# Decay differences of a chunked scan as two products a chunk, y in a bank of its own, and identity products in one chunk

## The chip, the cores and the metric

The program runs on the 8 cores of one Trainium2 chip (two dies of four cores). Each core executes the same instructions; the time is that of the slowest core, in microseconds (us) on the device, as a median of runs. Each core has five engines with a queue each: TensorE (PE, whose weight loads are listed as PEld), VectorE (DVE), ScalarE (ACT), GpSimd (POOL) and SyncE (SP, which here issues DMAs). Engines wait for each other only by semaphores.

## The reference, cut to what matters

The program is a chain of four layers over a residual stream x of shape (8, 512, 128), each with feed-forward parts around a mixing part. The change touches the mixing part of the first layer, a selective state-space scan ("mamba") with 8 heads of 32 features and a state of 16:

```
xBC = silu(conv4(xBC) + conv_b)              # 256 + 16 + 16 channels: x, B, C
dt  = softplus(... + dt_bias);  A = -exp(A_log)
def step(h, inp):                            # over 512 positions
    dA = exp(dt_t * A)                       # one decay per head
    h  = dA * h + dt_t * x_t (outer) B_t
    y_t = h . C_t + D_param * x_t
y = layernorm(y) * ln_gamma + ln_beta;  y = sigmoid(y @ W_gate.T + b_gate) * y
out = concat([silu(z0) * x0, y]) @ W_out.T
```

## The kernel before

Every core computes the first layer for all 8 batches; `mamba_scan` is its scan. A batch of 512 positions is cut into four chunks of 128 (chunk number ci = 4b + c). Within a chunk the recurrence is written as matrices: for head h, E_h[s, t] = exp(cum_h[t] - cum_h[s]) for s <= t and 0 otherwise, where cum is the running sum of dt*A; y is then the product of x*dt with E_h times B_s . C_t, plus a term from the state H carried between chunks.

`rates` and `sums` compute dt, the sums and the weights for all batches before the first chunk. The sums are split into three bfloat16 parts that lie in rows 0, 32 and 64 onwards of `cumT`, 8 heads each, positions along the columns.

What one chunk does, by engine:

- PE, `chunk_front(c+1)`: two transposes of x, one of B, and the product B.C, all into bank `T` (bank 2 or 3 by parity), L1891 to L1893. `chunk_differences(c+1)`: into banks 0 and 1, per bank, the negated row sums (L1901, 512 columns), a mask of large negative numbers through an identity (L1902, 512 columns) and four column sums of 128 columns each (L1905). `chunk_turn(c-1)`: turns y of the chunk before back to positions (L1933). `chunk_back(c)`: the state's part (L1918), the new state (L1919) and eight products per head (L1926); the last wait for the finished y of the chunk before, since they share bank 4 with it. Then `project` of the next batch (L1873), as PROJECTED lays them out: items 0 and 1 in chunk 0, 2 in chunk 1, none in chunk 2, 3 and 4 (the gate's projections) in chunk 3, and 5 and 6 after the front of the next batch's chunk 0.
- ACT: copy of x and B from the bank to `xt` (L2018), the exponential of the differences into `Eb` (L2025), the first tap of the convolution (L2003) and, at the batch's end, four silu of the convolved inputs (L2046 to L2051) and two of the gate (L2057). Exponential and silu lie in different tables, so ACT loads a table twice a batch.
- DVE: `finish` (y into SBUF, L2241 or L2243), `advance` (L2219, L2221), `skip` (L2231), `mix` (Eb times B.C, L2206, read from the PSUM bank), the other taps (L2191), and once a batch `measure` of four chunks of y (L2249, L2252).
- POOL: weights of x (L2077, L2078), fading of the state (L2084), the taps of one feature tile (L2090).

Each queue's order is written out by hand in the functions `one`; loops run over batches b = -1 (rates and first projections) to 7, and chunks inside. The next batch's projections and convolution run beside the scan of the current one.

Of the kernel before, what the change touches and what calls it, by code (L numbers as in the profile page):

```python
# [6 lines left out]
ALU = mybir.AluOpType  # L7
# [6 lines left out]
P = 128  # L14
# [62 lines left out]
def fused_macaron_kernel(nc, x_in, w_in, e_in, s_in, q_in, own_in, out):  # L77


    with ExitStack() as ctx:  # L80
# [11 lines left out]
        def w(name, rows=P):  # L92
# [13 lines left out]
        own = dict(env, NT=TPG, X=sb("own_X", [P, TPG, D]), XN=sb("own_XN", [P, TPG, D]),  # L106
                   XT=sb("own_XT", [P, TPG * P]), MV=sb("own_MV", [P, TPG, 2]))
# [3 lines left out]
        mamba(env)  # L111
        own.update(attention_tiles(own, ctx), WE=sb("WE", [P, E_COLS]), experts_landed=ctx.enter_context(nc.semaphore("experts_landed")))
# [1609 lines left out]
def mamba_scan(env):  # L1722
# [4 lines left out]
    with ExitStack() as ctx:  # L1727
        sb, sem = phase(nc, ctx, "ms")
        sel = sb("sel", [P, MH * P], BF16)
        nsel = sb("nsel", [P, MH * P], BF16)  # L1730
        mask = sb("mask", [P, 4, P], BF16)
# [29 lines left out]
        cs_cleared, cum_cleared, logged = sem("cs_cleared"), sem("cum_cleared"), sem("logged")  # L1761
        weights_ready, rest_copied = sem("weights"), sem("rest_copied")
        slanded = sem("slanded")
# [30 lines left out]
        FIRST_ROWS = 2  # L1794

# [10 lines left out]
        @block.sync  # L1806
        def _(sp):

            sp.wait_ge(x_turned, G)
            sp.dma_start(sel32[:, :], env["s_in"]).then_inc(slanded, 16)  # L1810

        @block.tensor
        def _(pe):
# [33 lines left out]
            def turn_sums():  # L1847

                pe.wait_ge(steps, 14)
                pe.wait_ge(cs_cleared, 1)  # L1850
# [5 lines left out]
            def sums_copied():  # L1856
                pe.wait_ge(prep, 3)
                pe.wait_ge(cum_copied, 1)
                pe.wait_ge(cum_cleared, 1)
# [15 lines left out]

            def chunk_front(b, u, c):

                ci = b * 4 + c
                p = c % 2
# [8 lines left out]
                pe.wait_ge(mixed, ci + 1)  # L1888
                T = banks[2 + p]
# [17 lines left out]

            def chunk_back(b, u, c):
# [13 lines left out]
                pe.wait_ge(y_used, ci + 2)  # L1922
# [608 lines left out]
```

## Time and profile before

| | |
|---|---|
| median of 3 runs | 821.46 us (821.01 to 821.93) |
| profiled execution | 818.15 us, span of its slowest core 816.4 us |
| spans of the cores | 812.6 to 816.4 us |
| PE busy | 639.2 us (78%) |
| DVE busy | 530.0 us (65%) |
| ACT busy | 355.3 us (44%) |
| POOL busy | 206.7 us (25%) |

Busy time is a mean over many stages with different limits; the scan lies between about 95 and 322 us of the span. A line of the timeline is: start in us, length in us, engine, line of the kernel, instruction, output and input tiles, the count of merged instructions, and in brackets how long the engine stood idle before it and what ended that. The lengths of successive instructions of an engine can overlap, since they are pipelined.

### The profile page before, as it was taken

What the parts mean: (1) busy time and instruction counts of PE and PEld (TensorE: products, weight loads), DVE (VectorE), ACT (ScalarE), POOL (GpSimd) and SP (SyncE); (2) the same over time, 40 slices, a digit from 0 to 9 for tenths busy, and PEclk for the clock granted to TensorE, in tenths of its full rate; (3) what the DMA queues carried; (4) which work ended last, traced back from release to release, by engine and by line L of the source; (5) the groups of instructions that cost most, each with busy time, mean ns of one, the idle gap of its engine ahead of it and who ended that gap; (6) DMA issues with size and microseconds to landing.
All of it is one profiled execution on the core that took longest, in us unless ns stands there. A gap on an engine that the chain in (4) does not pass through costs nothing. (4 is left out here: it accounts for less than half of the span.)

```text
span 816.4 us, 10811 instructions; the slowest of 8 cores (812.6 to 816.4 us)
## 1 busy us (share of the span) xinstructions
PE 639.2 (78%) x3615; PEld 382.6 (47%) x3649; DVE 530.0 (65%) x1447; ACT 355.3 (44%) x590; POOL 206.7 (25%) x289
## 2 busy tenths in 40 slices
PE   0899677999999996999799796898495524677975
PEld 0786354545544453677687362222253312443443
DVE  5466884778777777353497568882676767647623
ACT  1454346676666663332354332267231243132451
POOL 0300223434334442344662141000011302200000
PEclk9999777999999998899899796699697656578998
DMA  9100000000000000000300000200000000002000
GB/s 264 61 1 1 0 26 1 1 1 2 1 1 2 1 1 1 1 2 1 104 1 0 0 1 20 50 2 1 0 1 1 0 0 1 0 6 63 3 1 13
DMA packets 5727, 13.06 MB, mean 16 GB/s; under 512 B 1352, under 2 KB 4264, under 8 KB 5288
## 3 DMA queue, kind: packets, MB, share of 16 engines
q1 hardware_dynamic: 5240, 9.38, 4.0%
q10 hardware_dynamic: 432, 2.99, 1.1%
q8 instruction: 29, 0.48, 0.3%
q14 instruction: 26, 0.21, 0.1%
HBM read 9.25 MB, written 0.26 MB: 12 GB/s over the span
## 5 line engine op out<-in xcount | busy, mean ns | idle before, releaser
L1623 DVE TENSOR_REDUCE a_mx<-PS 128x1 f32<-128x512 f32 (+3 forms) x128 | 67.6, 583 | 21.0 <-PE PS L1453 12.6
L1563 ACT ACTIVATE a_Pb<-PS 128x1024 f32<-128x1024 f32 (+3 forms) x64 | 52.8, 866 | 58.4 <-PE PS L1488 29.6
L1873 PE MATMUL PS<-XT,W 128*128 128x512 f32 (+1 forms) x112 | 61.6, 662 | 0.0
L458 ACT ACTIVATE r_gates<-PS,W 128x256 f32<-128x256 f32 x96 | 41.0, 475 | 46.8 <-PE PS L415 44.7
L2206 DVE TENSOR_TENSOR XN<-XN,PS 128x1024 f32<-128x1024 f32 x32 | 38.7, 1211 | 20.6 <-ACT ms_xt L2018 18.0
L409 PE MATMUL PS<-XT,W 128*128 128x256 f32 x192 | 49.6, 396 | 1.6 <-DMA own_slot<-own 1.6
L415 PE MATMUL PS<-r_c,W 128*128 128x256 f32 x192 | 47.8, 386 | 0.0
L1451 PE MATMUL PS<-Ks,Qs 128*128 128x512 bf16 (+3 forms) x120 | 42.0, 394 | 6.5 <-DVE a_mx L1623 4.0
L2025 ACT ACTIVATE XN<-PS 128x1024 f32<-128x1024 f32 x32 | 33.0, 1030 | 24.8 <-PE PS L1905 24.7
L409 PEld LDWEIGHTS PS<-XT,W 128*128 128x128 f32 x192 | 37.9, 199 | 7.7 <-DMA own_slot<-own 2.0
L415 PEld LDWEIGHTS PS<-r_c,W 128*128 128x128 f32 x192 | 36.7, 196 | 4.8
L319 DVE SCALAR_TENSOR_TENSOR X<-PS,X 128x512 f32<-128x512 f32 x16 | 11.0, 690 | 42.2 <-PE PS L304 38.7
L1486 PE MATMUL PS<-Qs,Ks 128*128 128x512 bf16 (+3 forms) x123 | 33.9, 351 | 5.5 <-DMA Qs<-a_mT 3.6
L2077 POOL TENSOR_TENSOR ms_xw<-ms_xt,mb_ws 128x256 f32<-128x256 f32 x32 | 19.7, 615 | 66.3 <-ACT ms_xt L2018 66.3
L526 DVE TENSOR_TENSOR r_tmp<-r_gates,r_c 128x256 f32<-128x256 f32 x32 | 17.7, 552 | 29.0 <-ACT r_gates L458 28.5
L2191 DVE SCALAR_TENSOR_TENSOR ms_acc<-PS,W,ms_acc 48x511 f32<-48x511 f32 (+5 forms) x48 | 35.3, 736 | 1.0
L289 PE MATMUL PS<-W,own_XN 128*128 128x128 f32 x28 | 9.4, 468 | 32.0 <-DVE own_XN L261 27.3
L1451 PEld LDWEIGHTS PS<-Ks,Qs 128*128 128x128 bf16 x128 | 12.4, 102 | 41.2 <-DVE a_mx L1623 31.3
L396 PE MATMUL PS<-W,XN 128*128 128x128 f32 x64 | 11.2, 311 | 26.1 <-DVE XN L367 26.1
L2415 PE MATMUL PS<-mo_nT,W 128*128 128x512 f32 x64 | 31.0, 630 | 0.1
L2380 POOL TENSOR_TENSOR mo_gy<-mo_gt,mo_nT 128x512 f32<-128x512 f32 x16 | 20.4, 1273 | 39.0 <-ACT mo_gt L2362 39.0
L1502 PE MATMUL PS<-a_Pb,Va 128*32 128x512 f32 (+3 forms) x256 | 29.0, 525 | 0.4 <-ACT a_Pb L1563 0.4
(407 smaller groups left out, 1569.5 us busy)
## 6 DMA issues: line engine op xcount, KB each, us to landing
W<-w ACTq DMA_DIRECT2D x1, 1900.0 KB, 17.2
W<-w SPq DMA_DIRECT2D x1, 1900.0 KB, 21.1
WE<-e SPq DMA_DIRECT2D x1, 1536.0 KB, 7.5
X<-x SPq DMA_DIRECT2D x2, 512.0 KB, 9.0
X<-x ACTq DMA_DIRECT2D x2, 512.0 KB, 9.2
Qs<-a_qparts SPq DMA_DIRECT2D x12, 80.0 KB
Ks<-a_kparts SPq DMA_DIRECT2D x12, 80.0 KB
r_w_raw<-q SPq DMA_DIRECT2D x1, 560.0 KB, 7.9
```

Source lines behind the costliest of these rows:

```text
L409: pe.matmul(banks[3 * h_ + k][:, 0:HALF], w(wx), rows, start=True, stop=False)
L415: pe.matmul(banks[3 * h_ + k][:, 0:HALF], w(u), c[:, h_, :], start=False, stop=True).then_inc(sums_ready, 1)
L458: act.activation(gates[:, h_, k, :], banks[3 * h_ + k][:, 0:HALF], fn, bias=w(b)).then_inc(gate_ready, 1)
L1451: mm = pe.matmul(bank[:, 0:cols], Qs[:, h, qt * P:(qt + 1) * P], Ks[:, h, 0:cols], start=True, stop=not causal)
L1486: mm = pe.matmul(bank[:, q0:N], Ks[:, h, kt * P:(kt + 1) * P], Qs[:, h, q0:N], start=True, stop=not causal)
L1563: act.activation(Pb[:, kt % 2, 2 * pair:2 * pair + 2, q0:N], PS[:, 2 * pair:2 * pair + 2, q0:N], ACT.Exp).then_inc(exped, 1)
L1623: take(kind, n, lambda bank: dve.tensor_reduce(mx[:, g % 2, qt * JH + j:qt * JH + j + 1], bank[:, 0:cols], AX_X, ALU.max))
L1873: pe.matmul(banks[6 + (7 * v + k) % 2][0:rows, :], env["W"][:, a:a + rows], XT[:, bass.ds(b * N, N)], start=True, stop=True).then_inc(p1_f ...
L2025: act.activation(Eb[:, ci % 2, :, :].rearrange("p (q h) t -> p q (h t)", q=2), PS[:, 0:2, :], ACT.Exp).then_inc(decay, 1)
L2191: dve.scalar_tensor_tensor(acc[0:rows, i, j:N], bank[0:rows, 0:N - j], w("convw", rows)[:, i * DCONV + 3 - j:i * DCONV + 4 - j], acc[0:row ...
L2206: dve.tensor_tensor(Eb[:, p, :, :], Eb[:, p, :, :], bcs, ALU.mult).then_inc(mixed, 1)
L2415: mm = pe.matmul(banks[2 + m], env["W"][:, a:a + P], nT[:, u, k, :], start=(k == 0), stop=(k == 1))
```

## The change

The row sums and column sums of a chunk now come out of one product per bank: ones lie beside the sums in rows 8 to 15, 40 to 47 and 72 to 79 of `cumT`, and the moving operand `steps_of` holds the negated selectors in the sums' rows and, in the rows of the ones, the sums themselves on a block diagonal. These diagonals are written by DMAs on SP's queue, eight for every two chunks, into one of two slots. The mask product goes; instead DVE multiplies B.C by a triangle (`triangle`, one 128x128 product), and `mix` takes the minimum of the exponential and 1 ahead of its product. B.C and the turned x use bank 2 alone, y of a chunk goes to bank 3 of its own, `measure` moves one chunk earlier, and in chunk 2, which has no projection, PE runs six identity products whose result nobody reads. The tiles of the later stages are allocated after the scan.

```
-        sel = sb("sel", [P, MH * P], BF16)
-        nsel = sb("nsel", [P, MH * P], BF16)
-        mask = sb("mask", [P, 4, P], BF16)
+        steps_of = sb("steps_of", [96, 2, 2, MH * P], BF16)
+        bct = sb("bct", [P, 2, P])
...
+            sp.wait_ge(prep, 1)
+            slots = steps_of[:, :, :, :].rearrange("p u c k -> p (u c) k")
+            sp.dma_start(slots[:, 1:4, :], slots[:, 0:1, :].to_broadcast([96, 3, MH * P])).then_inc(spread, 16)
+            sp.wait_ge(spread, 16)
+            for q in range(NT // 2):
+                if q < 4:
+                    sp.wait_ge(cum_copied, 1)
+                else:
+                    sp.wait_ge(rest_copied, q // 4)
+                if q >= 2:
+                    sp.wait_ge(diff, 2 * q - 2)
+                for h in range(MH):
+                    sp.dma_start(steps_of[MH + h:96:32, q % 2, :, h * P:(h + 1) * P],
+                                 cumT[h:96:32, 2 * q * P:(2 * q + 2) * P].rearrange("p (c t) -> p c t", c=2)).then_inc(diagonal[q % 2], 16)
...
             def turn_sums():
-                pe.wait_ge(cs_cleared, 1)
+                pe.wait_ge(ones_set, 3)
...
             def sums_copied():
-                pe.wait_ge(prep, 3)
                 pe.wait_ge(cum_copied, 1)
-                pe.wait_ge(cum_cleared, 1)
...
+            def keep_busy(b, v):
+                pe.wait_ge(p1_act, b * 5 + 3)
+                for _ in range(FILL):                      # FILL = 6
+                    pe.matmul(banks[6 + (7 * v + 4) % 2][:, 0:P], w("ident"), w("ident"), start=True, stop=True)
...
             def chunk_front(b, u, c):
-                pe.wait_ge(mixed, ci + 1)
-                T = banks[2 + p]
+                pe.wait_ge(triangled, ci)
+                T = banks[2]
...
             def chunk_differences(ci):
+                q2 = ci // 2
+                if ci % 2 == 0:
+                    pe.wait_ge(diagonal[q2 % 2], 16 * MH * (q2 // 2 + 1))
                 pe.wait_ge(decay, ci + 1)
-                cum = cumT[:, bass.ds(ci * P, P)]
+                cum = cumT[0:96, bass.ds(ci * P, P)]
                 for q in range(2):
-                    pe.matmul(banks[q], cum, nsel[:, q * 512:(q + 1) * 512], start=True, stop=False)
-                    pe.matmul(banks[q], idb[:, :], mask[:, :, :].rearrange("p a b -> p (a b)"), start=False, stop=False)
-                    for h in range(4):
-                        k = 4 * q + h
-                        mm = pe.matmul(banks[q][:, h * P:(h + 1) * P], sel[:, k * P:(k + 1) * P], cum, start=False, stop=(h == 3))
+                    mm = pe.matmul(banks[q], cum, steps_of[:, q2 % 2, ci % 2, q * 512:(q + 1) * 512], start=True, stop=True)
                 mm.then_inc(diff, 1)
...
             def chunk_back(b, u, c):
-                pe.wait_ge(y_used, ci + 2)
+                pe.wait_ge(skipped, ci * 2)
...
             def chunk_turn(ci):
                 pe.wait_ge(skipped, (ci + 1) * 2)
+                pe.wait_ge(y_used, ci + 2)
-                    mm = pe.transpose(banks[4][:, DI + m * P:DI + (m + 1) * P], yT[:, m * P:(m + 1) * P], w("ident"))
+                    mm = pe.transpose(banks[3][:, m * P:(m + 1) * P], yT[:, m * P:(m + 1) * P], w("ident"))
...
             def one(b, u, scan, proj):                     # PE
+                        if scan and not PROJECTED[c]:
+                            keep_busy(b + 1, v)
...
             def rates():                                   # POOL
-                pool.memset(cumT[96:P, :], 0.0).then_inc(cum_cleared, 1)
...
             def rates():                                   # DVE
-                dve.tensor_copy(mask[:, :, :], w("negT").unsqueeze(1).to_broadcast([P, 4, P])).then_inc(prep, 1)
                 dve.memset(cs, 0.0).then_inc(cs_cleared, 1)
+                dve.wait_ge(cs_cleared, 1)
+                for part in range(3):
+                    dve.memset(cs[:, :, 32 * part + MH:32 * part + 2 * MH], 1.0).then_inc(ones_set, 1)
...
             def select_rows():
-                dve.tensor_copy(sel[:, :], sel32[:, :]).then_inc(prep, 1)
-                dve.tensor_scalar(nsel[:, :], sel32[:, :], -1.0, None, ALU.mult).then_inc(prep, 1)
+                dve.tensor_scalar(steps_of[:, 0, 0, :], sel32[0:96, :], -1.0, None, ALU.mult).then_inc(prep, 1)
...
+            def triangle(ci):
+                p = ci % 2
+                dve.wait_ge(xt_ready, ci + 1)
+                dve.tensor_tensor(bct[:, p, :], banks[2][:, DI + 16:DI + 16 + P], w("tri"), ALU.mult).then_inc(triangled, 1)
...
             def mix(b, c):
+                triangle(ci)
                 dve.wait_ge(decay, ci + 2)
-                bcs = banks[2 + p][:, DI + 16:DI + 16 + P].unsqueeze(1).to_broadcast([P, MH, P])
-                dve.wait_ge(xt_ready, ci + 1)
-                dve.tensor_tensor(Eb[:, p, :, :], Eb[:, p, :, :], bcs, ALU.mult).then_inc(mixed, 1)
+                dve.wait_ge(triangled, ci + 1)
+                dve.scalar_tensor_tensor(Eb[:, p, :, :], Eb[:, p, :, :], 1.0, bct[:, p, :].unsqueeze(1).to_broadcast([P, MH, P]),
+                                         ALU.min, ALU.mult).then_inc(mixed, 1)
...
             def one(b, u, scan, proj):                     # DVE
-                    if scan and c == TPG - 1:
-                        measure(max(b * 4 - 1, 0), TPG if b else TPG - 1)
+                    if scan and c == TPG - 2:
+                        measure(max(b * 4 - 2, 0), TPG if b else TPG - 2)
...
-            measure(G * TPG - 1, 1)
+            measure(G * TPG - 2, 2)
```

## Rows read from the trace of the kernel before

**Rows 1.** Windows, one batch: length, then busy time and count by engine, clock

```profile
189.60:213.30 23.70, 22.37 (x167) 11.71 (x170) 18.38 (x40) 15.43 (x23) 9.91 (x14) 1.00 0.00 1
```

**Rows 2.** Timeline of DVE, one batch: the mixes and two waits

```profile
189.62 1.22 DVE L2206 TENSOR_TENSOR XN<-XN,PS 128x1024 f32<-128x1024 f32 x1 [0.37 <-ACT XN L2025]
...
194.16 0.42 DVE L2219 TENSOR_TENSOR ms_t<-PS,mb_ecum 128x256 f32<-128x256 f32 x1 [0.54 <-PE PS L1919]
...
195.34 1.20 DVE L2206 TENSOR_TENSOR XN<-XN,PS 128x1024 f32<-128x1024 f32 x1
...
199.15 0.42 DVE L2219 TENSOR_TENSOR ms_t<-PS,mb_ecum 128x256 f32<-128x256 f32 x1 [0.73 <-PE PS L1919]
...
200.34 1.20 DVE L2206 TENSOR_TENSOR XN<-XN,PS 128x1024 f32<-128x1024 f32 x1
...
207.37 1.22 DVE L2206 TENSOR_TENSOR XN<-XN,PS 128x1024 f32<-128x1024 f32 x1 [1.43 <-ACT ms_xt L2018]
...
213.30 1.22 DVE L2206 TENSOR_TENSOR XN<-XN,PS 128x1024 f32<-128x1024 f32 x1 [0.38 <-ACT XN L2025]
```

**Rows 3.** Timeline of PE, chunk 1: differences, turn, state

```profile
191.25 0.39 PE L1901 MATMUL PS<-ms_nsel,mb_cumT 128*128 128x512 bf16 x1
...
192.57 0.39 PE L1933 MATMUL PS<-W,ms_yT 128*128 128x128 f32 x2
...
192.89 0.69 PE L1918 MATMUL PS<-ms_H,ms_CT 16*128 16x256 f32 x2
```

**Rows 4.** Timeline of ACT and PE, from one batch to the next

```profile
202.11 1.28 ACT L2046 ACT_TABLE_LOAD   x1
...
203.47 1.98 PE L1873 MATMUL PS<-XT,W 128*128 128x512 f32 x4
...
205.25 0.61 ACT L2051 ACTIVATE ms_xc<-ms_acc 128x512 f32<-128x512 f32 x1
...
205.92 0.44 PE L1891 MATMUL PS<-W,ms_xc 128*128 128x128 f32 x2 [0.47 <-ACT ms_xc L2051]
...
208.59 0.38 PE L1891 MATMUL PS<-W,ms_xc 128*128 128x128 f32 x2
...
210.95 1.28 ACT L2025 ACT_TABLE_LOAD   x1 [1.06 <-PE PS L1905]
```

**Rows 5.** Instructions of three lines of DVE: min/median/max ns, first and last start, forms

```profile
L2280 DVE TENSOR_TENSOR mb_mlp<-XN,PS x16: 680/686/689, 136.9 to 304.5; 128x512 f32<-128x512 f32 x16
...
L2219 DVE TENSOR_TENSOR ms_t<-PS,mb_ecum x24: 424/425/426, 146.8 to 317.9; 128x256 f32<-128x256 f32 x24
...
L1028 DVE SCALAR_TENSOR_TENSOR r_w_t<-r_w_v,r_w_magic x1: 1319/1319/1319, 67.3 to 67.3; 128x1120 f32<-128x1120 f32 x1
```

**Rows 6.** Timeline of PE after the scan: products of 128 columns

```profile
334.34 1.95 PE L304 MATMUL PS<-W,mo_ml 128*128 128x128 f32 x16
```

**Rows 7.** SP's issues of DMAs, and a product that waits for one

```profile
L1374 SPq DMA_DIRECT2D Qs<-a_qparts x24: 587/589/668, 501.7 to 745.7; - x24
...
110.49 0.33 SPq L1810 DMA_DIRECT2D XN<-s  x1
...
519.94 0.78 SPq L1388 DMA_DIRECT2D Qs<-a_mT  x1
...
522.08 1.03 PE L1486 MATMUL PS<-Qs,Ks 128*128 128x512 bf16 x2 [0.90 <-DMA Qs<-a_mT]
```

**Rows 8.** Timeline of ACT ahead of the first chunk

```profile
124.92 1.02 ACT L1989 ACTIVATE mb_cumT<-PS 96x1024 bf16<-96x1024 bf16 x1
...
128.82 1.02 ACT L2025 ACTIVATE XN<-PS 128x1024 f32<-128x1024 f32 x1 [2.87 <-PE PS L1905]
```

**Rows 9.** A window without PE work (columns as rows 1), and a wait

```profile
113.00:118.00 5.00, 0.04 (x1) 0.00 (x0) 3.44 (x9) 3.13 (x4) 0.00 (x0) 0.57 0.03 12
...
72.60 1.13 PE L425 MATMUL PS<-XT,W 128*128 128x512 f32 x2 [1.82 <-DVE r_c L529]
```

**Rows 10.** Timeline of DVE, the last measure of four chunks

```profile
319.13 1.38 DVE L2249 BATCH_NORM_STATS2 ms_st<-mb_Y 128x6 f32<-128x256 f32 x4
```

More of the change, by code:

```diff
@@ L105, in fused_macaron_kernel @@
         load_inputs(env, x_in, w_in, own_in)
+        tgate_rnn(env, "r0", weights=True)
+        mamba(env)
         own = dict(env, NT=TPG, X=sb("own_X", [P, TPG, D]), XN=sb("own_XN", [P, TPG, D]),
                    XT=sb("own_XT", [P, TPG * P]), MV=sb("own_MV", [P, TPG, 2]))
-        tgate_rnn(env, "r0", weights=True)
-        mamba(env)
         own.update(attention_tiles(own, ctx), WE=sb("WE", [P, E_COLS]), experts_landed=ctx.enter_context(nc.semaphore("experts_landed")))
@@ L1760, in mamba_scan @@
         raw, steps, act_done, cum_sums, cum_turned, cum_copied = (sem(n) for n in ("raw", "steps", "act_done", "cum_sums", "cum_turned", "cum_copied"))
-        cs_cleared, cum_cleared, logged = sem("cs_cleared"), sem("cum_cleared"), sem("logged")
+        cs_cleared, ones_set, logged = sem("cs_cleared"), sem("ones_set"), sem("logged")
         weights_ready, rest_copied = sem("weights"), sem("rest_copied")
+        spread, diagonal = sem("spread"), [sem(f"diagonal{i}") for i in range(2)]
+        triangled = sem("triangled")
         slanded = sem("slanded")
@@ L1794, in mamba_scan @@
         FIRST_ROWS = 2
+        FILL = 6
         TAPPED = [((0, 1), (0, 2), (0, 3)), ((1, 1), (1, 2)), ((1, 3),), ()]
@@ L1874, in project @@
                           start=True, stop=True).then_inc(p1_full, 1)
+            def keep_busy(b, v):
+                pe.wait_ge(p1_act, b * 5 + 3)
+                for _ in range(FILL):
+                    pe.matmul(banks[6 + (7 * v + 4) % 2][:, 0:P], w("ident"), w("ident"), start=True, stop=True)
             def chunk_front(b, u, c):
                 ci = b * 4 + c
-                p = c % 2
                 cols = slice(c * P, (c + 1) * P)
@@ L1982, in decays @@
                 act.activation(ry, rt, ACT.Exp).then_inc(act_done, 1)
-                act.wait_ge(prep, 3)
+                act.wait_ge(prep, 1)
             def copy_sums():
@@ L2017, in chunk_inputs @@
                     act.wait_ge(intra, ci - 1)
-                act.activation(xt[:, p, :], banks[2 + p][:, 0:DI + 16], ACT.Copy).then_inc(xt_ready, 1)
+                act.activation(xt[:, p, :], banks[2][:, 0:DI + 16], ACT.Copy).then_inc(xt_ready, 1)
             def chunk_decay(ci):
@@ L2096, in rates @@
                     normalise(pool, g * TPG + TPG - 1).then_inc(pool_normed, 1)
-                pool.wait_ge(pool_normed, G)
-                pool.memset(cumT[96:P, :], 0.0).then_inc(cum_cleared, 1)
-                pool.wait_ge(cum_cleared, 1)
             def one(b, u, scan, proj):
@@ L2236, in finish @@
                 b, c = divmod(ci, TPG)
-                own = banks[4][:, DI:2 * DI]
+                own = banks[3][:, 0:DI]
                 dve.wait_ge(y_sums, ci + 1)
```

## Prediction

> **What bounds the kernel now.** I read the windows first. In one batch of the scan PE is busy 22.37 of 23.70 us and DVE 18.38, at the full granted clock [rows 1]: PE is the fuller engine, but an engine this full can still be waited for by the other, so the order within the batch decides. The instants of the decay products on DVE ("mix", L2206) show it [rows 2]: from chunk 1 to 2 is 5.72 us, to 3 5.00, to chunk 0 of the next batch 7.03, and to its chunk 1 5.93. That is 23.68 us for a batch, and seven such turns make up the scan. Inside the pieces DVE stands 0.54 and 0.73 us until PE's state product has ended [rows 2]; PE got there late because six passes of differences, 191.25 to 192.57, stand ahead of the turn and the state product [rows 3]. At the batch's end ACT's silu chain holds PE, and PE holds ACT: table load at 202.11, front of chunk 0 at 205.92, chunk 0's mix at 207.37, and the next table load only at 210.95 [rows 2, 4]. So the scan is a loop through all three engines; a cheaper PE step pays only where it is the late one.
>
> **The change, part by part.** My clock t is zero where chunk 0's mix starts now (207.37); lines are those of before. Four pieces follow.
>
> *Differences.* Six passes took 1.32 us, 0.22 each; two remain, so 0.88 us leave PE's queue in each chunk [rows 3]. 96 rows instead of 128 I price at nothing: L1918's product of 16 rows and 256 columns, 0.69 us for its two instructions [rows 3], is no shorter per column than a full one of 512 columns, 1.13 for two [rows 9].
>
> *Triangle and mix.* New on DVE is a 128x128 product from PSUM. 512 columns took 0.686 us and 256 took 0.425 [rows 5], so 128 take about 0.29; with the wait of mix on it, 0.35 us a chunk (bounds 0.29 and 0.42). Mix itself becomes a three-operand form, both inputs in SBUF: 1120 columns took 1.319 us [rows 5], so 1024 take 1.22, which is today's 1.22 [rows 2]: nothing gained. [...]
>
> *Piece chunk 0 to 1* (was 5.93). PE ends its projections and starts front(1) at 1.22 as today (208.59), since the triangle of chunk 0, which front(1) now waits for because bank 2 is single, is over by 0.35. The table load came 2.36 us after that start [rows 4]; with four passes fewer it comes 1.49 after, at 2.71, and mix(1) stands 2.35 behind it: 5.06. The removed wait on the finished y (PE waited for it ahead of the eight products) is hidden in this. From the new start of mix(0) at 0.35 the piece is 4.71.
>
> *Chunk 1 to 2* (5.72) and *2 to 3* (5.00). DVE's two waits go, less 0.07 that a dependent start keeps, and the triangle comes in: 5.72 - 0.47 + 0.35 = 5.60; 5.00 - 0.65 + 0.35 = 4.70. From here DVE has no gap: mix(1) 5.06, mix(2) 10.66, mix(3) 15.36. PE now waits some 0.9 us for triangle(2) ahead of front(3).
>
> *Chunk 3 to 0* (7.03). Two moves meet here. The measure of four chunks (1.38 for the statistics, 0.4 for the aggregates and their wait [rows 10]) is put ahead of the last tap: mix 1.13, measure 1.8, tap 0.75, so the tap ends at 19.1. The first of the two gate projections that stay in this chunk needs that tap (same bank), and waits for it from about 17.5; the two take 1.9 us (203.47 now [rows 4]) and end at 21.0; front(0) follows. From front to mix was 1.45 [rows 2, 4], so the triangle starts at 22.45, and mix at 22.80: piece 7.44. On the other side, six identity products stand ahead of the next differences. Sixteen float32 instructions of this shape ran in 1.95 us [rows 6], 0.12 each; a product is two, so the six take 1.4. Then differences at 15.2, exponential 15.9 to 16.9, and the silu chain of 3.75 (205.86 less 202.11 [rows 4]) ends at 20.6: 0.4 before the projections do. The fill is covered by the projections with 0.4 us to spare; beyond that it costs its full length.
>
> New batch: 4.71 + 5.60 + 4.70 + 7.44 = 22.45, gain **1.2 us**; over seven turns **-8.4**. The bounds of the triangle (0.06 on four) and of dependent starts (0.1 on five) give 0.5 to 1.9 a batch, -3.5 to -13.3.
>
> *Start.* The selectors' diagonals are now written by SP: eight DMAs for a pair of chunks, the first eight only after the sums are copied to SBUF, which ends at 125.94 [rows 8]. The broadcast before them is issued as soon as DVE has negated the selectors, ahead of the whole chain of sums; I take it as landed by then. A strided SBUF copy of this kind held SP's queue 0.589 us [rows 7]; eight with 0.04 between are 5.0. One such copy issued at 519.94 for 0.78 freed PE at 522.08 [rows 7], 1.4 us after its issue. So 125.94 + 5.0 + 1.4 = 132.3; two passes at 1.2 GHz and their end about 1.0, as I let the clock be down after the wait; exponential of chunk 0 at 133.3, where it was at 128.82 [rows 8]. The silu chain is queued behind it on ACT and front(0) behind that; projections 3 and 4 wait on PE too, with room. Cost **+4.5**; at 0.33 an issue (plain rows [rows 7]) +2.4, at 0.78 +6.0. The mask copy, the second selector cast and POOL's memset go; I price them at nothing, because DVE then waits for PE's rates and POOL for ACT's shifted copies. [...] In the steady batches SP is free after diff(1) at about 2.0, issues until 7.6, data at 9.1, needed at 15.2: hidden by 6 us.
>
> *End.* The last batch has no taps. Mix(1) is 0.87 earlier, but the single bank makes front wait for the triangle, and the gain is not added to. The measure of four chunks, which today covers the turn of the last chunk [rows 10], comes before it, so turn and finish (0.7) are bare, and two chunks instead of one are measured behind them (0.5): 1.2 - 0.7 = **+0.5** (bounds 0 and 1.2).
>
> Sum: -8.4 + 4.5 + 0.5 = **-3.4 us** against the profiled execution (818.15, a span of 816.4 and 1.75 around it), which lies 0.4% under the median 821.46; I put the difference on the median: **818.1**. A difference of 0.2%, 1.6 us, is about what the runs can tell.
>
> **Rivals.**
> *The start is cheap* (issue nearer 0.33, or the clock comes back sooner than the 1.2 GHz I let it have at the first front): -8.4 + 1 + 0.5 = -6.9, 814.6. For it, SP's plain issues are short; against it, the strided copies [rows 7].
> *The batch gives nearly nothing*: triangle, front and copy serialise behind one bank, and the new waits leave 0.5 a batch: -3.5 + 5.0 = +1.5, 821 to 823. For it, PE and DVE are coupled four times a batch and each 0.1 counts 28 times; against it, the two waits that must go [rows 2].
> *The fill is on the path* (slower). Place: PE, chunk 2, ahead of the next batch's differences. If the weight loads are not hidden, an instruction costs about 0.3 and the fill 3.6: front(0) goes to 22.9, the batch to 24.3, 0.6 longer than now, +4 over the turns, +9 in all, 830. It decides from 0.18 an instruction (2.2 us), where the gain is eaten. Against it, the sixteen [rows 6]; a half clock would do the same.
> *The clock falls.* It fell to 1.2 GHz in 113 to 118, where PE had 0.04 us of work and the granted clock is 0.57 [rows 9], but 1.82 us of waiting at 72.60 left the two products after it at 1.13 us together [rows 9], full speed. My longest wait is 1.6 (for the tap). Were that stretch lost each batch, some 4 us of projections and fronts would double: +25, 843.
> *More gain*, 1.8 a batch: -12.6 + 5.0 = -7.6, 813.9.
>
> **How the numbers follow.** Forecast case 0.50 (815.5 to 820.5), cheap start 0.17, more gain 0.06, little gain 0.16, fill on the path 0.07, clock 0.04. Faster by over 0.2% takes the first three less the forecast's upper edge: 0.64. Same: the edge and half of little gain, 0.17. Slower: the rest, 0.19. The range leaves out the last two and part of the gain's tail: 812.5 to 823.5.
>
> **What would show it.** Differences of 0.4 us on PE; mix(1) 4.7 after mix(0); no DVE idle until the last tap; PE waiting before front(3) and before projection 3; a batch of 22.5 us; the first exponential of the scan near 133; eight SP issues of 0.6 in a row; granted clock 1.00 in the scan. Wrong if the fill exceeds 1.8 us, if the batch is still over 23.2, or if the clock row of the scan shows under 0.95.

## The result and the profile after

The changed kernel takes **836.32 us** (median of 4 runs, 833.6 to 839.39) against 821.24 us in the same set of runs: a ratio of 1.0185, 95% interval 1.0136 to 1.0234. It is 15 us slower where 818.1 was forecast. The profiled execution took 833.6 us. In some executions the cores of one die run at a lower clock and longer (one of e16: 872.7 to 880.4 us at 0.76 to 0.77, the other die 808.8 to 814.0 at 0.87 to 0.88); those are left out, which leaves too few of e1 and e10 for an interval, so their profiled executions stand instead.

The cores no longer run alike. Cores of the changed kernel: span and mean granted clock.

```profile
core 0: 831.8 us, clock 0.860
...
core 4: 821.0 us, clock 0.865
```

The scan is read by its turns: from the start of a batch's first silu (L2070; L2046 before) to that of the next, in the timeline of ACT. Lengths of the seven turns, in us:

| kernel, core | first silu | turns 1 to 7 |
|---|---|---|
| before, 0 | 131.07 | 24.9, then 23.7 six times |
| after, 0 | 136.10 | 23.6, 22.8, 27.9, 23.4, 28.2, 23.1, 27.8 |
| after, 4 | 135.34 | 23.6, 24.3, 23.9, 23.9, 25.5, 22.3, 23.4 |

A silu stands in the middle of a batch's end, so a turn whose first silu is held up looks short. Batches counted from mix of chunk 0 to mix of the next chunk 0, the second to the seventh:

| kernel, core | batches 2 to 7, from mix to mix |
|---|---|
| before, 0 | 23.7 five times, then 24.0 |
| after, 0 | 25.7, 25.6, 25.7, 25.6, 25.7, 25.5 |
| after, 4 | 23.9, 23.9, 23.9, 25.5, 23.4, 23.4 |

Core 0 carries the loss: 812.9 us before, 831.8 now. Of these 18.9 us the first mix is 5.4 late, the seven batches are 10.6 longer (177.7 against 167.0), from the last mix of a chunk 0 to the last aggregate are 20.1 us instead of 19.3, and 2.1 lie in the stages behind, which the prediction's sum did not hold. The first products there run at a granted clock of 0.50 for some 8.9 us behind the last aggregate, where it was some 6.9; whether that is all of the 2.1 stays open. On core 4 the seven batches are only 0.9 longer than before.

Why one turn is 22.3 and another 28 shows in the granted clock. Windows of the changed kernel (columns as [rows 1]), first of core 0 over a batch's end, then of core 4 over the two batches of 23.39 us.

```profile
180.00:185.00 5.00, 2.75 (x23) 1.31 (x22) 4.65 (x12) 4.38 (x6) 2.59 (x2) 0.86 0.01 1
185.00:190.00 5.00, 5.00 (x10) 2.24 (x9) 1.39 (x5) 1.92 (x4) 0.19 (x1) 0.50 0.01 3
190.00:195.00 5.00, 5.00 (x20) 2.24 (x19) 2.78 (x5) 0.68 (x2) 2.37 (x3) 0.62 0.00 0
```

```profile
260.86:284.25 23.39, 20.43 (x141) 10.80 (x140) 20.36 (x43) 15.50 (x22) 11.67 (x15) 1.00 0.01 2
284.25:307.64 23.39, 20.44 (x141) 10.80 (x140) 20.36 (x43) 15.50 (x22) 11.68 (x15) 1.00 0.01 3
```

[rows 1] had 22.37 us of PE work in 23.70; these batches of core 4 have 20.43 in 23.39. So with the clock at 1.00 throughout, the changed kernel gains only 0.3 us a batch of the 1.2 that were forecast. The silu turn of 22.3 on that core follows a fall and is no measure of it. The mixes of the first of these batches:

```profile
260.86 1.34 DVE L2234 SCALAR_TENSOR_TENSOR XN<-XN,ms_bct 128x1024 f32<-128x1024 f32 x1
...
275.92 2.31 DVE L2234 SCALAR_TENSOR_TENSOR XN<-XN,ms_bct 128x1024 f32<-128x1024 f32 x1
...
284.25 1.34 DVE L2234 SCALAR_TENSOR_TENSOR XN<-XN,ms_bct 128x1024 f32<-128x1024 f32 x1
```

Mix of chunk 3 takes 2.31 us, and the piece from it to the next chunk 0 is 8.33 us where 7.44 was put, at full clock. On core 0 the clock is at 0.50 just where PE is the late engine. Timeline of the changed kernel, core 0, the end of a batch.

```profile
179.48 2.31 DVE L2234 SCALAR_TENSOR_TENSOR XN<-XN,ms_bct 128x1024 f32<-128x1024 f32 x1
179.62 1.08 POOL L2114 TENSOR_TENSOR ms_acc<-ms_acc,XN 128x510 f32<-128x510 f32 x1
...
180.84 1.89 POOL L2114 TENSOR_TENSOR ms_acc<-ms_acc,ms_shifted 128x509 f32<-128x509 f32 x1
181.71 1.39 DVE L2278 BATCH_NORM_STATS2 ms_st<-mb_Y 128x6 f32<-128x256 f32 x4
181.93 0.64 PE L1947 MATMUL PS<-XN,ms_xdt 128*32 128x128 f32 x16 [0.56 <-DVE XN L2234]
...
183.43 0.71 DVE L2213 SCALAR_TENSOR_TENSOR ms_acc<-PS,W,ms_acc 128x509 f32<-128x509 f32 x1
184.26 3.78 PE L1889 MATMUL PS<-XT,W 128*128 128x512 f32 x4 [1.68 <-DVEq L2218]
...
189.23 3.78 PE L1889 MATMUL PS<-XT,W 128*128 128x512 f32 x4
189.76 0.29 DVE L2224 TENSOR_TENSOR ms_bct<-PS,W 128x128 f32<-128x128 f32 x1 [3.62 <-ACT ms_xt L2042]
```

PE waits 0.56 us for mix and 1.68 for the last tap, which stands behind the measure. The two pairs of projections, 1.98 us each in [rows 4], then take 3.78 each, and DVE stands 3.62 us. Mix of chunk 3 takes 2.31 us instead of 1.20 [rows 2], beside GpSimd's two tap additions.

On core 4 the clock falls elsewhere: in chunk 2, in the products that follow PE's wait for the triangle ahead of the front of chunk 3 (0.50 from 201 to 203 us). The six identity products after that wait, then those of a turn that kept its clock (1.00 from 268 to 284); the wait for the tap that follows in that turn left the clock up as well.

```profile
197.90 0.44 PE L1913 MATMUL PS<-W,ms_xc 128*128 128x128 f32 x2 [0.70 <-DVE ms_bct L2224]
...
201.95 2.35 PE L1897 MATMUL PS<-W 128*128 128x128 f32 x12
...
271.19 0.44 PE L1913 MATMUL PS<-W,ms_xc 128*128 128x128 f32 x2 [0.70 <-DVE ms_bct L2224]
...
274.39 1.60 PE L1897 MATMUL PS<-W 128*128 128x128 f32 x12
...
280.71 1.98 PE L1889 MATMUL PS<-XT,W 128*128 128x512 f32 x4 [1.68 <-DVEq L2218]
```

So a wait doesn't bring the clock down each time. Behind two places it falls in many turns: (a) the wait for the triangle ahead of the front of chunk 3, and (b) the waits for mix and tap at the batch's end. Waits of PE on core 0 (us in total, times, longest):

```profile
PE PS L1889 <- DVEq L2218: 11.0, 7, 1.7
PE PS L1913 <- DVE ms_bct L2224: 7.3, 9, 1.1
PE PS L1947 <- DVE XN L2234: 3.8, 7, 0.7
```

The start, core 0: the copy of the sums, SP's issues, the first differences and the first exponential; [rows 8], of another core, had the copy at 124.92 and the exponential at 128.82. From the copy to the first silu every core now takes 11.7 us, where five took 6.2 to 6.4 and three 5.0.

```profile
124.44 1.02 ACT L2013 ACTIVATE mb_cumT<-PS 96x1024 bf16<-96x1024 bf16 x1
125.54 12.06 SPq L1827 DMA_DIRECT2D ms_steps_of<-mb_cumT  x16
132.72 1.01 PE L1926 MATMUL PS<-ms_steps_of,mb_cumT 96*128 96x512 bf16 x2 [7.39 <-issue]
133.77 1.02 ACT L2049 ACTIVATE XN<-PS 128x1024 f32<-128x1024 f32 x1 [8.31 <-PE PS L1926]
```

### The profile page after: what moved, and what is told of

Read it like the earlier page. It is cut to its first block and busy times, and to the rows that moved or that the text cites. A ratio compares the mean times of both kernels' runs of the same rounds, so it can differ in the third digit from the quotient of the medians.

```text
span 831.8 us, 10580 instructions; the slowest of 8 cores (821.0 to 831.8 us)
## 1 busy us (share of the span) xinstructions
PE 635.9 (76%) x3396; PEld 379.0 (46%) x3413; DVE 542.0 (65%) x1480; ACT 355.6 (43%) x590; POOL 215.9 (26%) x288
## 5 line engine op out<-in xcount | busy, mean ns | idle before, releaser
L1889 PE MATMUL PS<-XT,W 128*128 128x512 f32 (+1 forms) x112 | 72.2, 765 | 11.0 <-DVEq L2218 11.0
L2234 DVE SCALAR_TENSOR_TENSOR XN<-XN,ms_bct 128x1024 f32<-128x1024 f32 x32 | 47.6, 1487 | 4.9 <-ACT XN L2049 2.2
L1889 PEld LDWEIGHTS PS<-XT,W 128*128 128x128 f32 (+1 forms) x112 | 21.5, 221 | 37.1 <-issue 22.7
L1947 PE MATMUL PS<-XN,ms_xdt 128*32 128x128 f32 x512 | 29.6, 280 | 3.8 <-DVE XN L2234 3.8
## 6 DMA issues: line engine op xcount, KB each, us to landing
W<-w SPq DMA_DIRECT2D x1, 1900.0 KB, 21.4
```

What stands on the lines that cost most here:

```text
L1889: pe.matmul(banks[6 + (7 * v + k) % 2][0:rows, :], env["W"][:, a:a + rows], XT[:, bass.ds(b * N, N)], start=True, stop=True).then_inc(p1_f ...
L2234: dve.scalar_tensor_tensor(Eb[:, p, :, :], Eb[:, p, :, :], 1.0, bct[:, p, :].unsqueeze(1).to_broadcast([P, MH, P]), ALU.min, ALU.mult).the ...
```

## The experiments

Two theories to begin with. *Clock*: the passes were taken from an engine that now waits in places, and its granted clock falls. *Order*: measure, the slowed mix and the one bank lengthen the loop whatever the clock. The batches of 23.39 us already show a part of *order*; the expectations, which take 22.3 us for a turn at full clock, were written without them. Turn lengths below are those of turns 2 to 7 over all eight cores, from silu to silu, unless a core or a batch from mix to mix is named; one turn of each run is 0.3 to 0.6 us longer on all cores (22.64 beside 22.31) and is not counted apart.

**e1.** `measure` in its old place behind the last tap.

```
-                    if scan and c == TPG - 2:
-                        measure(max(b * 4 - 2, 0), TPG if b else TPG - 2)
+                    if scan and c == TPG - 1:
+                        measure(max(b * 4 - 1, 0), TPG if b else TPG - 1)
```

> The statistics of four chunks go back behind the last tap of the batch. Theory 'clock' (the time was lost because TensorE, with a third of its passes gone, waits long enough in places that its granted clock falls to half; with the clock up a turn takes 22.3 us, with it down 23.4 to 28): the wait of 1.7 us for the tap goes and with it the turns of 28 us, but the fall ahead of the six identity products stays: turns of 23.4 to 23.9, clock of the scan 0.93, 825 to 830 us. Theory 'order' (the loop is longer because the measure and the slowed mix stand ahead of the tap, clock or not): the tap comes 1.8 us earlier, projection 3 doesn't wait, every turn is about 1.7 us shorter than in the changed kernel, 822 to 825 us.

Measured: profiled execution 826.22 us. No turn of 25 us and more is left; 23.9 on most cores, and 22.3 in two turns of cores 1 and 7 in which the clock held, though mix took 2.31 to 2.33 there. PE no longer waits for the tap, and the falls of place (b) are gone though no work was added, as *clock* said. But *order* has its part: at full clock a batch from mix to mix is 22.3 us with the measure behind the tap (core 1) and 23.39 with it ahead (core 4 above).

**e2.** GpSimd's last taps wait for mix.

```
                         for j in ((), (1,), (2, 3), ())[c]:
+                            if scan and j == 2:
+                                pool.wait_ge(mixed, b * 4 + 6)
                             later_tap(b + 1, j)
```

> GpSimd's two last tap additions of a batch wait until the decay products (mix) of chunk 3 are done. Mix of chunk 3 should be 1.22 us again instead of 2.0 to 2.4. Theory 'order': tap and projection 3 come 1.0 us earlier in each of seven turns, 836 less 7 is 829 us. Theory 'clock': mix is shorter all the same, but the turns keep lengths of 23.4 to 28 by where the clock falls; the time follows the clock row and not the mix, 828 to 838 us, with the granted clock of the scan no higher than 0.93.

Measured: 828.7 us, 1.009 (1.006 to 1.012); turns of 23.9 on every core. All mixes of the changed kernel, then of e2 (min/median/max ns):

```profile
L2234 DVE SCALAR_TENSOR_TENSOR XN<-XN,ms_bct x32: 1224/1226/2459, 140.6 to 331.6; 128x1024 f32<-128x1024 f32 x32
```

```profile
L2236 DVE SCALAR_TENSOR_TENSOR XN<-XN,ms_bct x32: 1224/1226/1411, 143.4 to 324.2; 128x1024 f32<-128x1024 f32 x32
```

The collision is real and goes. The time alone suits both theories. Each turn from the second on has a fall behind place (a), so this run doesn't show what the collision costs at full clock; e13 does.

**e3.** Six more identity products ahead of the gate projections of chunk 3.

```
+                        if scan and c == TPG - 1:
+                            keep_busy(b + 1, v, AHEAD)         # AHEAD = 6
                         for k in PROJECTED[c]:
                             project(b + 1, v, k)
```

> Six more identity products (1.44 us at full clock) stand ahead of the two gate projections of chunk 3, where TensorE waited 1.1 to 1.7 us for the last tap. Theory 'clock': TensorE is busy over the wait, the clock no longer falls at the batch's turn, the turns of 28 us go, and those of 23.4 to 23.9 with a fall ahead of the first six stay: 824 to 829 us. Theory 'order': nothing changes, as the tap is as late as before, and the products may even hold the projections up by 0.2: 836 to 838 us.

Measured: 829.19 us, 1.0098 (1.0061 to 1.0135). Work that nobody needs made the kernel faster by 7 us; the turns of 28 are gone, lengths from 22.3 to 25.6 stay. On core 2 the clock holds from the second batch to the end of the seventh:

```profile
161.00:302.00 141.00, 131.98 (x928) 73.62 (x928) 122.07 (x257) 93.83 (x133) 71.15 (x85) 1.00 0.01 2
```

Still each of its batches takes 23.4 us from mix to mix, with 2.0 to 2.3 us for mix of chunk 3: with the measure ahead of the tap, full clock alone doesn't bring 22.3.

**e4.** The passes put back: each product of the differences three times.

```
-                for q in range(2):
+                for q in (0, 1) * 3:
                     mm = pe.matmul(banks[q], cum, steps_of...
```

> Each of the two products of the differences is issued three times, so TensorE has as many passes of 512 columns as the kernel before (the work removed is put back, everything else of the change stays). Theory 'clock': the granted clock is 1.00 over the whole scan as in the kernel before, no turn is over 24.5 us, and the kernel is faster than the changed one although it does more: 824 to 832 us. Theory 'order': 0.88 us more stand in TensorE's queue in each of 28 chunks, half of them on the path: 845 to 860 us.

Measured: 845.16 us, 1.029 (1.025 to 1.033); nearly all turns 25.10. One window of core 3:

```profile
190.00:215.00 25.00, 23.57 (x157) 12.34 (x157) 20.59 (x43) 15.17 (x23) 11.66 (x14) 1.00 0.01 2
```

Each theory has half: the clock is back at 1.00, as *clock* said, and the time is that of *order*. With the rest of the order alike, the passes are worth 25.10 - 23.39 = 1.7 us a batch at full clock, half of their four times 0.88: 0.86 in the piece from chunk 0 to 1, but 0.06 from chunk 3 to 0 (8.39 against 8.33), where PE waits for the late tap all the same (8.7 us in seven waits, core 5). The change removed real work from the path; its other parts give back 1.4 us of it at full clock (25.10 against 23.66).

**e5.** Differences ahead of the front within a batch.

```
-                    if scan and c < TPG - 1:
-                        chunk_front(b, u, c + 1)
                     if scan and c < TPG - 1 or proj and c == TPG - 1:
                         chunk_differences(b * 4 + c + 1)
+                    if scan and c < TPG - 1:
+                        chunk_front(b, u, c + 1)
```

> Inside a batch the two products of the differences go ahead of the front instead of behind it, so TensorE does them while it would wait for the triangle. Theory 'lull' (the clock falls 2.5 us after TensorE's wait of 0.7 us ahead of the front of chunk 2, because of that wait): the wait shrinks to 0.3 us, the fall in the identity products goes, turns are 22.3 us where they were 23.9: 820 to 828 us, as far as the wait for the tap still costs some turns of 28 us. Theory 'load' (the whole stretch carries too little TensorE work since the passes went, whatever the place of a wait): the falls stay, 832 to 838 us. If the order alone matters: 7 turns by 0 to 0.4 us, 833 to 837 us.

Measured: 838.71 us, 1.0221 (1.020 to 1.024); turns of 22.8 to 28.2. The time is nearer to *load*, but *lull* is right on place (a): the wait there, which stands ahead of the front of chunk 3 and not of chunk 2 as the text has it, shrank (7.3 us in all to 3.9 on core 0), and its falls went though no work was added. Those of place (b) now come on every core.

**e6.** As e5, and chunk 2's differences issued twice.

```
-                for q in range(2):
+                for q in (0, 1) * n:                       # n = 2 for chunk 2, else 1
```

> As e5, and in the chunk where TensorE waits ahead of the front of chunk 2 the two products are issued twice, which fills the wait (0.44 us of repeated work a batch). Theory 'lull': no fall in the identity products in any turn; those turns are 22.3 to 22.5 us: 816 to 826 us, faster than e5. Theory 'load': 0.44 us in 22 of work changes little: falls stay, 832 to 838 us.

Measured: 848.34 us, 1.0328 (1.0308 to 1.0347), which neither theory gave. The edit meant to hold the clock made it worse, and the timeline of core 1 says how:

```profile
214.18 0.65 PE L1947 MATMUL PS<-XN,ms_xdt 128*32 128x128 f32 x16 [1.22 <-DVE XN L2234]
216.51 3.78 PE L1889 MATMUL PS<-XT,W 128*128 128x512 f32 x4 [1.68 <-DVEq L2218]
```

The wait of place (a) shrank (7.3 us in all to 0.9) and the six identity products run at full clock; PE then waits 1.22 and 1.68 us at place (b), where mix took 2.57 us, and the clock falls in that second wait: turns of 24.4 to 28.4 on this core.

**e7.** e1 and e2 together, and four of the first eight diagonals issued by ScalarE.

```
-                for h in range(MH):                        # SP
+                for h in range(MH if q else MH // 2):
...
+                act.wait_ge(spread, 16)
+                act.wait_ge(cum_copied, 1)
+                for h in range(MH // 2, MH):
+                    act.dma_start(steps_of[MH + h:96:32, 0, :, ...], cumT[h:96:32, 0:2 * P]...)
```

> Measure behind the tap (as e1), GpSimd's last two taps behind mix (as e2), and four of the first eight diagonals issued from ScalarE's queue beside SyncE's four. Both theories of the turns: 23.9 us with the clock fallen, 21.2 to 22.3 us where it isn't. The start: first exponential of the scan about 2.4 us earlier, near 131.4 where it was at 133.8, as four issues of 0.6 us leave the chain; if the copies' landing and not their issue sets the time, no earlier than 133. Time 819 to 825 us; over 826 if the start gains nothing.

Measured: 825.68 us, 1.005 (1.0033 to 1.0067). Turns of 23.9, but 22.3 on core 7 in all turns after the first and in some of cores 2, 3, 5 and 6. The start on core 0:

```profile
126.69 1.02 ACT L2013 ACTIVATE mb_cumT<-PS 96x1024 bf16<-96x1024 bf16 x1
127.80 3.98 ACTq L2017 DMA_DIRECT2D ms_steps_of<-mb_cumT  x4
134.15 1.02 ACT L2054 ACTIVATE XN<-PS 128x1024 f32<-128x1024 f32 x1 [6.44 <-PE PS L1926]
```

From copy to exponential 7.46 us instead of 9.33: 1.9 gained of the 2.4 expected, since an issue on ScalarE's queue takes 1.00 us.

**e8.** No fill.

```
-        FILL = 6
+        FILL = 0
```

> The six identity products of chunk 2 are left out, nothing else. Theory 'clock': with 1.44 us less of TensorE's work the clock falls as often or oftener, and the projections and fronts run at half speed: turns of 24 to 28 us, 834 to 845 us. Theory 'order': the fill was on the path of the differences and the silu chain, or cost nothing: turns 0 to 1.4 us shorter, 826 to 836 us.

Measured: 853.09 us, 1.0355 (1.0315 to 1.0395), worse than either theory said; turns of 27 us on most cores. The clock is at 0.50 from the batch's end on (core 4):

```profile
190.00:195.00 5.00, 3.71 (x5) 1.54 (x6) 2.83 (x11) 1.75 (x3) 0.00 (x0) 0.50 0.02 3
195.00:200.00 5.00, 5.00 (x11) 2.27 (x10) 2.23 (x3) 0.99 (x2) 2.17 (x2) 0.50 0.00 0
```

**e9.** e7 with the six products moved into chunk 3.

```
+                        if scan and c == TPG - 1:
+                            keep_busy(b + 1, v)
                         for k in PROJECTED[c]:
                             project(b + 1, v, k)
-                        if scan and not PROJECTED[c]:
-                            keep_busy(b + 1, v)
```

> The three edits of e7, and the six identity products moved from chunk 2 (ahead of the next batch's differences) into chunk 3, ahead of the two gate projections. At full clock a turn of e7 is 22.3 us and TensorE waits 1.2 us for the silu chain ahead of front 0; the exponential of the next chunk 0 and the silu chain come 1.44 us earlier without the products in front, so a turn is 21.1 us. Theory 'place' (the products were on the path at full clock): turns with a clock of 1.00 are 21.0 to 21.3 us. Theory 'load': with the products gone from the stretch in which the clock falls, it falls as often or oftener, turns of 23 to 28 us. If the clock holds: 808 to 813 us; if it falls: 825 to 845 us.

Measured: 817.3 us, 0.9968 (0.9946 to 0.999). Most turns 21.4 to 21.95 at a clock of 1.00, a few with falls up to 24.1. So the six were on the path at full clock, by 0.4 to 0.9 us a turn (22.3 less 21.95 and 21.4) and not 1.2.

For e10 to e16 a helper runs n identity products into bank 0 once its last reader is done:

```
+            def fill_wait(ci, n):
+                pe.wait_ge(decay, ci)
+                for _ in range(n):
+                    pe.matmul(banks[0][:, 0:P], w("ident"), w("ident"), start=True, stop=True)
```

**e10.** e7 with three products ahead of the front of chunk 2.

```
+                    if scan and proj and c == 1:
+                        fill_wait(b * 4 + c + 2, 3)
                     if scan and c < TPG - 1:
                         chunk_front(b, u, c + 1)
```

> The three edits of e7, and three identity products (0.72 us) where TensorE waits 0.70 us for the triangle ahead of the front of chunk 2. Theory 'lull' (that wait, 2.5 us ahead of the fall, brings it on): no turn of 23.9 us is left, 22.3 to 22.4 us on every core, granted clock 1.00 over the scan: 812 to 816 us. Theory 'load': the fall moves or stays, turns of 23 to 24 us on most cores, 818 to 826 us.

Measured: profiled execution 817.8 us; every turn from the second on is 22.3 on every core, at a clock of 1.00. The text puts the wait at the front of chunk 2; it is at that of chunk 3. The products stand one chunk earlier and make PE 0.66 us later (191.25 to 191.91 on core 0), so that it doesn't come to wait. PE's waits for the triangle, 7.3 us nine times above:

```profile
PE PS L1919 <- DVE ms_bct L2239: 2.6, 3, 1.1
```

**e11.** The diffs of e9 and e10 together.

> e9 and e10 together: the six products in chunk 3 and three in the wait ahead of the front of chunk 2. If filling that wait holds the clock and the six were on the path: turns of 21.1 us at a clock of 1.00, 805 to 811 us. If the six are needed where they were: falls, turns of 23 us and more, 820 to 840 us.

Measured: 818.55 us, 0.9956 (0.9932 to 0.998); turns of 22.0, no fall, but 0.9 us longer than expected; the time lies between the two answers.

**e12.** e10 and four products ahead of front 0.

```
                 if proj:
+                    if scan:
+                        fill_wait(b * 4 + 6, 4)
                     chunk_front(b + 1, v, 0)
```

> e10, and four identity products (0.96 us) also in the wait for the silu chain ahead of front 0; TensorE then has work nearly everywhere in the batch. Theory 'lull' or 'load' alike: if too little work is the cause, the granted clock is 1.00 over the whole scan on every core and every turn 22.3 to 22.5 us: 812 to 817 us. If the clock still falls, the cause is not a lack of work, and 820 us or more.

Measured: 818.19 us, 0.9961 (0.994 to 0.9982), 1 us over what was expected; all turns 22.3, clock 1.00, as e10.

**e13.** The changed kernel with e10's three products alone (the diff of e10).

> The changed kernel with one edit: three identity products (0.72 us) ahead of the front of chunk 2, as in e10, which make TensorE so much later that it doesn't wait 0.70 us for the triangle ahead of the front of chunk 3. If that wait alone brings the clock down, all turns are 22.3 us and the time is 818 to 822 us. If the wait of 1.7 us for the tap brings it down by itself, turns of 25 to 28 us stay: 828 to 838 us.

Measured: 826.34 us, 1.007 (1.0044 to 1.0097), between the two answers. Turns of 22.3 to 22.45 beside ones of 23.7 to 25.2. Most of the latter have a fall at place (b) (core 1):

```profile
205.07 3.52 PE L1889 MATMUL PS<-XT,W 128*128 128x512 f32 x4 [1.50 <-DVEq L2226]
```

The three products also shift the queues against each other: mix of chunk 3 takes 1.33 to 1.36 us in the first seven batches of every core but the fifth, which keeps the collision. Mixes of core 0, chunk 3 and the next chunk 0 of the second and the fifth batch, both at a clock of 1.00:

```profile
201.09 1.33 DVE L2242 SCALAR_TENSOR_TENSOR XN<-XN,ms_bct 128x1024 f32<-128x1024 f32 x1
...
208.45 1.34 DVE L2242 SCALAR_TENSOR_TENSOR XN<-XN,ms_bct 128x1024 f32<-128x1024 f32 x1
...
248.00 2.62 DVE L2242 SCALAR_TENSOR_TENSOR XN<-XN,ms_bct 128x1024 f32<-128x1024 f32 x1
...
256.64 1.33 DVE L2242 SCALAR_TENSOR_TENSOR XN<-XN,ms_bct 128x1024 f32<-128x1024 f32 x1
```

From chunk 3 to 0 are 7.36 us without the collision and 8.64 with it. So with the measure ahead of the tap the slowed mix costs its whole 1.3 us, at full clock. A batch without it takes 22.44 us, the forecast's 22.45.

**e14.** The changed kernel with the three products of e10 and the edit of e1: both places mended, the start, GpSimd's taps and the six left as changed.

> e13 with the measure back behind the last tap (as e1). If both waits bring the clock down, here no fall is left: turns of 22.3 us, granted clock 1.00, 816 to 820 us, and GpSimd's taps beside mix cost nothing at full clock. If the slowed mix is on the path at full clock, turns are 23.3 us and the time 823 to 827 us.

Measured: 819.17 us, 0.9984 (0.997 to 0.9999). All turns 22.31, clock 1.00 (core 4):

```profile
190.00:215.00 25.00, 23.73 (x158) 12.82 (x157) 21.98 (x49) 17.82 (x26) 12.48 (x15) 1.00 0.01 3
```

Mix is again 1.33 to 1.35 us but for one batch a core, as in e13. In that one it takes 2.63, and with the measure behind the tap from chunk 3 to 0 are 7.30 us against 7.24: here the collision costs nearly nothing.

**e15.** e12 with the diff of e8.

> e12 without the six identity products of chunk 2: three ahead of the front of chunk 2 and four in the wait for the silu chain are all the filling there is. Where the clock holds, the next chunk 0's exponential and the silu chain are 1.44 us earlier and a turn is 21.0 to 21.6 us: 808 to 814 us. If the six are needed for the clock, turns of 23 to 28 us and 825 us or more.

Measured: **815.75 us, 0.9935 (0.9914 to 0.9955)**, the lowest time here, though its interval overlaps those of e9, e11, e12 and e16. Turns 21.67, a little over the forecast, two cores with one of 23.7. The six identity products cost 0.64 us a turn at full clock (e12 less e15); seven products elsewhere do their service without standing on the path.

**e16.** e10's products one chunk later, ahead of the front of chunk 3.

```
-                    if scan and proj and c == 1:
+                    if scan and proj and c == 2:
```

> e7 with the three products of e10 moved from ahead of the front of chunk 2 to ahead of the front of chunk 3, into the wait itself. If it is the wait that brings the clock down: turns of 22.3 us and 815 to 819 us, as e10. If e10 held the clock because its products stood earlier, before the stretch that lacks work: falls stay, turns of 23.9 us, 822 to 828 us.

Measured: 818.53 us, 0.9958 (0.9934 to 0.9982); all turns 22.3, no fall. Whether the products fill the wait or make PE too late for it, the clock holds.

The runs give back the loss in two steps: some 9 us with e13 (1.0185 to 1.007) and some 7 more with e14 (to 0.9984). Neither step is the clock alone, since e13 also ends most collisions. The batches from mix to mix part the two causes. On core 0 of the changed kernel batches 2 to 7 take 25.6 us on average, at full clock 23.39, and without the slowed mix 22.44 (e13): so in this order 0.95 us a batch are the slowed mix with the measure behind it and 2.2 the clock's. On core 4 (24.0 on average) it is 0.95 and 0.6. The two overlap: with a fall behind place (a) a batch takes 23.9 with the slowed mix (core 4) and without it (e2). What decides in a single turn whether a wait lets the clock fall stays open, as core 4 above kept it through both.

## Why the prediction was wrong

**The step that failed** is the piece chunk 3 to 0, put at 7.44 us, in two of its terms.

The first is "mix 1.13" at its head, from mix "in SBUF" at 1.22, "nothing gained". Mix of chunk 3 took 2.31, and as measure and tap stand behind it, the tap came that much later: 8.33 us for the piece at full clock, 23.39 for the batch (core 4). That is 0.95 us a batch, most of the gain of 1.2, lost without any fall of the clock. With mix at 1.34 the piece is 7.36 and the batch 22.44 (e13).

The second is "the two take 1.9 us" for the projections behind the wait for the tap. The wait came as put (1.68 us); the two took 3.78 on core 0, because the clock fell in it. The reason was the reading that 1.82 us of waiting at 72.60 left the clock up [rows 9], which it did there (1.00 from 72 to 74 us). One wait after other work was taken for a rule. The rival *the clock falls* named this place and some 4 us for it; it cost 4.5 where it came (27.9 against 23.4), in three of core 0's seven turns. It had a chance of 0.04. (Its sum is off too: 28 us on 818.1 are 846, not 843.) It named one place of two: place (a), which the text saw as PE waiting 0.9 us before front(3), was given no price.

**Right at full clock, in three pieces of four.** The mixes of core 4 stand at 260.86, 265.57, 271.24 and 275.92: pieces of 4.71, 5.67 and 4.68 where 4.71, 5.60 and 4.70 were put. The 0.07 and 0.08 kept in them for a dependent start are the author's estimate, which no row shows; the two instructions that had waited now start 0.11 and 0.10 us behind the end of the one ahead of them (L2248 at 269.67 and 274.35). The gain of 1.2 us a batch shows only where both the clock holds and mix isn't slowed (e13; 1.36 in e14), and -8.4 over the turns became +10.6 on core 0 and +0.9 on core 4.

**Mix from SBUF**: undisturbed 1.224 to 1.226 us, as put. Beside GpSimd's two last taps it took 2.31, which was not seen. That GpSimd's work beside it is the cause is shown by e2: with the taps behind mix no mix is over 1.42 on any core, and the last tap takes 1.09 instead of 1.89. [rows 2] read one input from PSUM and were never longer than 1.22; the one at 207.37 ran beside GpSimd's two weights of x, 0.62 us each (L2077 and L2078 at 207.35, core 6), while the one from SBUF beside the same two took 1.34 and the second of them 1.59 (260.86 and 261.07, core 4). At full clock the slowed mix of chunk 3 costs next to nothing with the measure behind the tap (e1's 22.3 with a mix of 2.33; e14), and 0.95 to 1.3 us a batch with the measure ahead of it (core 4; e13).

**The fill**, 1.4 us "covered by the projections with 0.4 us to spare": the length is right (1.60 modelled for twelve instructions, 0.13 each; the rival's 0.3 is about a weight load and a product one after the other, 0.192 (L304, PEld) and 0.12 in the kernel before), and it costs 0.64 us a turn once projection 3 doesn't wait for the tap (e15). While it waits, no run here leaves the fill out at full clock. That it does something was not in the sum: without it the time is 17 us more (e8).

**Start, +4.5**: the first silu is 5.0 late on core 0; from the end of the copy to the exponential 8.3 us against 2.9. An issue took 12.06 / 16 = 0.75 us, where 0.63 with its gap was put; over eight that is the 1.0 us by which the exponential came later than forecast, counted from the copy. So the issues of these small strided copies are the larger part of the way from the copy to the first product: eight take 6.0 us, behind the eighth 1.15 us pass, and e7, with half of SP's issues gone, gained 1.9 us. The two differences and their end, put at 1.0, took 1.05 (132.72 to 133.77) at a granted clock of 0.50. The 1.2 GHz that the prediction puts there, and for 113 to 118, stands as an estimate: half of the 2.33 columns a ns of the six passes in [rows 3] (512 in 0.22 us). The traces give the granted clock as a share, 0.57 over that window of the kernel before and 0.50 from 114 to 118.

**End, +0.5**: from the last mix of a chunk 0 to the last aggregate 19.9 us on core 4 and 20.1 on core 0 against 19.3: +0.6 and +0.8, as put. With the measure back (e1) it is 18.8. So the measure's new place costs 1.0 us there, put at 1.2.

**Triangle** 0.27 to 0.29, put at 0.29, and from its start to mix's 0.38 to 0.40 where mix waits for it alone (core 4), put at 0.35; **differences** 0.44 a chunk: both right. The range's upper end, 823.5, left out the clock case. Two of the signs that were to show the prediction wrong came: a batch over 23.2 us (23.39 even at full clock), and a granted clock under 0.95 (0.90 over the seven turns of core 0).

## What to carry to other kernels

Here work taken from a busy TensorE was worth its time only where the waits that appeared in its place left the clock up: a batch took 22.44 us at 1.00 with mix not slowed (e13) and 25.6 with the falls to 0.50 and mix slowed on core 0, where it had taken 23.7. So look for every new wait, and price the stretch behind it at the lower clock too: two projections of 1.98 us took 3.78. Three products and a reader that comes earlier gave 17 us together (e14); the passes removed are worth 1.7 us a batch at full clock (e4). Mix with two SBUF operands took up to 2.64 us beside GpSimd's taps and 1.22 alone, and what the slower one cost was set by what stood behind it in the queue: 1.3 us with the measure there ahead of the tap (e13), 0.06 with the tap first (e14). Measure a loop from an instruction that waits for all of the turn before: a mark in the middle of a batch's end made one turn look 1 us too short here.

## What the runs showed of the hardware

The clock's falls repeat from turn to turn: on e7's core 7 six turns in a row kept 1.00, on its core 0 each turn of 23.9 us had a fall. A wait of 0.70 us in a stretch where PE is busy most of the time can precede a fall, and waits of 0.70 and 1.68 us in one turn (core 4) can pass without. Identity products of 128 columns, of no use to the result, decide much here: leaving six of them out cost 17 us (e8), three more with the measure put back gave 17 (e14). Mix with both inputs in SBUF takes 1.22 to 1.23 us alone and 1.73 to 2.64 beside GpSimd's two tap additions, one of which then takes up to 1.89 instead of 1.08. An issue of the diagonals, small strided SBUF copies, holds SP's queue 0.75 us (12.06 for sixteen) and ScalarE's 1.00 (3.98 for four, e7).
